# The drain of a pipelined decoder layer on one core: the order of the last sequence's norm, query product and router work changed, constant products cut from 15 to 6

## The edit

In the drain alone, the order changes on three engines. VectorE applies the second norm of the last sequence (`ln_apply(2, ...)`) ahead of the third norm's statistics of the sequence before it, and applies that sequence's third norm between the low parts of `xn2T` and `v2`. TensorE runs the query product before it turns the router rows, and the router product behind the scores; ScalarE's copy of the turned router rows moves behind the high part of the query. Of constant products, three ahead of the scores go away, five ahead of the turned probabilities become two, and four ahead of the values product become one. For the last sequence's choices, the difference of its two best logits (`gap`) is taken between the maxima and their indices, and no longer behind the one-hot sum.

```diff
--- before.py
+++ after.py
@@ -956,15 +956,13 @@
                 if f is not None:
                     pe.wait_ge(z_ready, f + 1)
                     turn_tiles(4, y).then_inc(zT_ps, 1)
-                if last_cross:
-                    turn_router_rows(b - 1, 0)
                 if b is not None:
                     if first(b):
                         pe.wait_ge(split_lo, N_DVE_SPLIT)
                     pe.wait_ge(xn2T_ready, b + 1)
                     by_feature(6, xn2T, xwq).then_inc(q_ps, 1)
                 if last_cross:
-                    router(b - 1, 1)
+                    turn_router_rows(b - 1, 0)
                 if f is not None:
                     if first(f):
                         score_weights()
@@ -976,10 +974,10 @@
                 if b is not None:
                     if not last_ffn:
                         pe.wait_ge(v2_ready, b + 1)
-                    if last_cross:
-                        keep_clock(2, 3)
                     pe.wait_ge(qT_hi, b + 1)
                     by_token(7, qT, ctx, qT_ready, b + 1).then_inc(score_ps, 1)
+                if last_cross:
+                    router(b - 1, 1)
                 def count_choices():
 
                     if a is not None:
@@ -1018,7 +1016,7 @@
                     pe.wait_ge(fT_ready, f * 4 + 2)
                     ffn_out(0, 0, FC // 2)
                 if last_cross:
-                    keep_clock(2, 5)
+                    keep_clock(2, 2)
                 if b is not None:
                     pe.wait_ge(pr_ready, b + 1)
                     turn_tiles(7, pr).then_inc(prT_ps, 1)
@@ -1052,7 +1050,7 @@
                 if f is not None and not last_ffn:
                     ffn_out(1, 0, 2)
                 if last_cross:
-                    keep_clock(2, 4)
+                    keep_clock(2, 1)
                 if b is not None:
                     pe.wait_ge(prT_hi, b + 1)
                     pe.wait_ge(v2_ready, b + 1)
@@ -1316,8 +1314,6 @@
                 if b is not None:
                     if not last_ffn:
                         values(b, 7)
-                if last_cross:
-                    copy_router_rows(b - 1, 0)
                 if f is not None:
                     act.wait_ge(zT_ps, f + 1)
                     copy(hT[0], bank(4)).then_inc(hT_hi, 1)
@@ -1331,6 +1327,7 @@
                         last = act.activation(qT[0][:, c, :], bank(6)[:, c, :], ACT.Identity, bias=bg_sb[:, c:c + 1])
                     last.then_inc(qT_hi, 1)
                 if last_cross:
+                    copy_router_rows(b - 1, 0)
                     own_rows(rows_cross)
                 if a is not None:
                     features(1)
@@ -1551,12 +1548,19 @@
 
             CHOICE_STEPS = 3
 
+            def choice_gap(r):
+                if not first(r):
+                    dve.wait_ge(egap_ready, r)
+                dve.tensor_tensor(gap[:, :], best[:, :, 1], best[:, :, 0], ALU.subtract).then_inc(gap_ready, 1)
+
             def choose(r):
 
                 for t in range(TS):
                     last = dve.max(best[:, t, :], logits[:, t, :])
                 last.then_inc(chosen, 1)
                 hold(dve, chosen, r * CHOICE_STEPS + 1)
+                if buffer_of(r) == 2:
+                    choice_gap(r)
                 for t in range(TS):
                     last = dve.max_index(best_at[:, t, :], best[:, t, :], logits[:, t, :])
                 last.then_inc(chosen, 1)
@@ -1629,6 +1633,11 @@
                     dve.tensor_reduce(nmax[:, g, :], ps[:, g, :].rearrange("p (h m) -> p h m", h=H), AX_X, ALU.max,
                                       negate=True).then_inc(nmax_ready, 1)
 
+                def router_rows(seq):
+                    if not first(seq):
+                        dve.wait_ge(rows_kept, seq)
+                    ln_apply(3, seq, lambda t: x_tile(seq, t), xn3, xn3_ready)
+
                 def hidden(g):
                     rest(fT[1][:, 2 * g:2 * g + 2, :], relu[:, g % 2], fT[0][:, 2 * g:2 * g + 2, :],
                          relu_ready, f * 4 + (g + 1), fT_ready)
@@ -1639,6 +1648,8 @@
                     ln_apply(1, f, lambda t: y[:, t, :], y, z_ready)
                 if b is not None:
                     rest(xn2T[1], bank(6), xn2T[0], xn2T_hi, b + 1, xn2T_ready)
+                if last_cross:
+                    router_rows(b - 1)
                 if b is not None:
                     if not last_ffn:
                         rest(v2[1], bank(7), v2[0], v2_hi, b + 1, v2_ready)
@@ -1699,10 +1710,8 @@
                 if r is not None:
                     hold(dve, chosen, (r + 1) * CHOICE_STEPS)
                     dve.tensor_tensor(oh[:, :, :], hot[:, 0], hot[:, 1], ALU.add).then_inc(oh_ready, 1)
-                    if not first(r):
-                        dve.wait_ge(egap_ready, r)
-                    dve.tensor_tensor(gap[:, :], best[:, :, 1], best[:, :, 0], ALU.subtract)\
-                        .then_inc(gap_ready, 1)
+                    if buffer_of(r) != 2:
+                        choice_gap(r)
                 if last_ffn:
                     rest(v2[1], bank(6), v2[0], v2_hi, b + 1, v2_ready)
                 if first(i):
@@ -1752,6 +1761,8 @@
                     for h in range(H):
                         dve.wait_ge(aT_ps, a * 4 + (h + 1))
                         dve.tensor_tensor(aT[:, h, :], ps[:, h, 0:ATW], mask[:, :], ALU.mult).then_inc(aT_ready, 1)
+                if last_ffn:
+                    ln_apply(2, f, lambda t: x_tile(f, t), xn2, xn2_ready)
                 if b is not None:
                     hold(dve, x2_ready, b + 1)
                     ln_stats(3, b, lambda t: x_tile(b, t))
@@ -1760,15 +1771,11 @@
                 if nxt is not None:
                     dve.wait_ge(xn_kept, nxt)
                     ln_apply(0, nxt, lambda t: x_tile(nxt, t), xn_next, xn_ready)
-                if last_ffn:
-                    ln_apply(2, f, lambda t: x_tile(f, t), xn2, xn2_ready)
                 for p in splits_of(i)[1:]:
                     for n in range(3):
                         part_rest(p, n)
-                if b is not None:
-                    if not first(b):
-                        dve.wait_ge(rows_kept, b)
-                    ln_apply(3, b, lambda t: x_tile(b, t), xn3, xn3_ready)
+                if b is not None and not last_ffn:
+                    router_rows(b)
                 if a is not None:
                     num = ps[:, 0:TS, 0:H * V1W].rearrange("p t (h d) -> p t h d", h=H)
                     dve.wait_ge(num_ps, a + 1)
```

## The program it belongs to

```python
x = x + attn_block(layernorm(x), ...)      # phi features, prefix sums, Wo, LN, relu FFN, 1024 wide
x = x + cross(layernorm(x), ctx)           # below
x = x + experts(layernorm(x), Wg, W1, W2, W3)

def cross(image_emb, text_emb):            # (16, 256, 256) each
    q = einsum('bsd,ed->bse', image_emb, Wq) + bq
    k = einsum('bsd,ed->bse', text_emb, Wk) + bk
    v = einsum('bsd,ed->bse', text_emb, Wv) + bv
    probs = softmax(einsum('bqd,bkd->bqk', q, k) * D ** -0.5)
    return einsum('bqk,bkd->bqd', probs, v)

def experts(xf):                           # xf: (4096, 256)
    logits = xf @ Wg.T                     # 16 experts
    topw, topi = top_k(softmax(logits), 2)
    topw = topw / topw.sum(axis=-1, keepdims=True)
    for e in range(16):
        h = silu(xf @ W1[e]) * (xf @ W3[e])        # 176 wide
        out += gate[:, e] * (h @ W2[e])
```

## The kernel as it stood

| | us |
|---|---|
| time, median of 3 runs | 822.67 (821.59 to 822.88) |
| the profiled execution, its own time | 823.12 |
| its span | 821.3 |

### One profiled run, no edit

The page is one execution under the profiler, slowest core; times in us unless marked ns, Lnnn a source line. Parts: engine busy times, 40 slices in busy tenths (PEclk is TensorE's granted clock), DMA queues, the critical chain, the costliest instruction groups (busy, mean ns, idle before and its releaser), DMA issues.

```text
span 821.3 us, 21021 instructions
## 1 busy us (share of the span) xinstructions
PE 798.6 (97%) x5949; PEld 758.3 (92%) x5950; DVE 598.0 (73%) x1722; ACT 432.8 (53%) x1185; POOL 396.8 (48%) x567
## 2 busy tenths in 40 slices
PE   9999999999999999999999999999988999999995
PEld 8898999999999999999999999999987799999994
DVE  4757777888787877878787778887675566666663
ACT  4473554637265463737355453726243267667673
POOL 3332134444534454454535444353435358787875
PEclk9999999999999999999999999999999999999997
DMA  8786573655739284564828375573499458777780
GB/s 266 256 290 233 194 256 120 244 204 193 256 125 308 81 281 161 201 242 160 280 95 309 108 254 175 187 263 127 156 425 368 146 106 134 127 132 128 131 132 2
DMA packets 105673, 161.19 MB, mean 196 GB/s; under 512 B 10672, under 2 KB 69616, under 8 KB 104752
## 3 DMA queue, kind: packets, MB, share of 16 engines
q1 hardware_dynamic: 79264, 115.33, 42.0%
q0 software_dynamic: 15792, 35.17, 17.2%
q10 hardware_dynamic: 10576, 10.19, 4.7%
HBM read 50.14 MB, written 112.47 MB: 198 GB/s over the span
## 4 chain that ended last, share of the span: by engine, by line
PE 82%; DVE 6%; ACT 6%; issue 3%; DMA 1%; SPq 1%; POOL 1%; POOLq 0%; DVEq 0%; ACTq 0%
PE ps L797 70%; PE ps L808 5%; PE ps L1037 3%; PE ps L1147 2%; PE ps L1169 2%; ACT fT_hi L1305 2%; ACT relu_v L1306 2%; ACT phi L1292 1%; DVE fT_lo L1508 1%; DVE snmax L1681 1%; DVE smax L1677 1%; DVE pr L1670 1%; DVE xn_attn L1501 0%; ACT pr L1351 0%; DVE stat L1490 0%
## 5 line engine op out<-in xcount | busy, mean ns | idle before, releaser
L788 POOL DMA_INDIRECT out<-narrow,sidx x79 | 122.4, 1549 | 46.1 <-DVE sidx L1886 20.7
L1220 ACT ACTIVATE xn3T<-ps 128x512 f32<-128x512 f32 x17 | 10.2, 597 | 138.8 <-PE ps L808 136.2
L797 PE MATMUL ps<-w_hi,fT_hi 128*128 128x256 f32 x256 | 79.8, 312 | 2.4 <-DVE fT_lo L1508 2.1
L1292 ACT ACTIVATE phi<-ps,nmax 128x128 f32<-128x128 f32 x256 | 73.4, 381 | 9.2 <-DVE nmax L1629 9.0
L1508 DVE TENSOR_TENSOR fT_lo<-relu_v,fT_hi 128x512 fp32r<-128x512 f32 x64 | 52.3, 818 | 33.2 <-ACT relu_v L1306 33.0
L797 PE MATMUL ps<-w_lo,fT_hi 128*128 128x256 f32 x256 | 72.3, 282 | 0.0
L797 PE MATMUL ps<-w_hi,fT_lo 128*128 128x256 f32 x256 | 72.2, 282 | 0.0
L1306 ACT ACTIVATE relu_v<-ps,b_sb 128x256 f32<-128x256 f32 x128 | 69.1, 540 | 0.0
L1305 ACT ACTIVATE fT_hi<-ps,b_sb 128x256 fp32r<-128x256 f32 x128 | 68.0, 531 | 1.5 <-PE ps L797 1.5
L605 POOL TENSOR_TENSOR veps<-mv,eps_ln 128x2 f32<-128x2 f32 x48 | 10.8, 225 | 118.4 <-DVE mv L1494 118.4
L797 PE MATMUL ps<-hT_hi,w_hi 128*128 128x256 f32 x256 | 67.2, 284 | 0.0
(11 more groups left out here) (300 smaller groups left out, 2744.6 us busy)
## 6 DMA issues: line engine op xcount, KB each, us to landing
expert_rows<-zero_rows SPq DMA_DIRECT2D x16, 4352.0 KB, 16.0
narrow<-expert_rows ACTq DMA_DIRECT2D x71, 136.0 KB
expert_up_hi<-X SPq DMA_DIRECT2D x16, 352.0 KB, 2.7
e_lo<-expert_up_lo POOLq DMA_DIRECT2D x2, 2816.0 KB, 12.8
e_hi<-expert_up_hi POOLq DMA_DIRECT2D x2, 2816.0 KB, 22.1
part_raw<-in_E SPq DMA_DIRECT2D x30, 176.0 KB
expert_up_lo<-part_raw SPq DMA_DIRECT2D x15, 352.0 KB, 3.1
X<-in_x SPq DMA_DIRECT2D x16, 256.0 KB
```

The source lines that it names most:

```text
L788: pool.indirect_dma_start(out_rows, bass.IndirectOffsetOnAxis(sidx[:, u:u + 1], 0), yg[:, u, :], None, bounds_check=NT * P - 1, oob_is_err ...
L797: return pe.matmul(out_, lhsT, rhs, start=start, stop=stop)
L1220: return act.activation(out_, in_, ACT.Copy)
L1292: last = act.activation(phi[:, g, h, :], ps[:, g, h * M:(h + 1) * M], ACT.Exp, bias=nmax[:, g, h:h + 1])
```

## On the chip

The edit hardly moved the run time (-0.24%).

| | before | changed |
|---|---|---|
| time, median of 14 runs each, us | 822.06 (821.05 to 823.5) | 820.35 (819.2 to 821.36) |
| ratio | | 0.9976, 95% interval 0.9968 to 0.9985 |
| span of the profiled execution, us | 821.3 | 818.7 |

The ratio is 2.0 us of 822, with an interval from 1.2 to 2.6. The medians lie 1.7 us apart.

A forecast was written before the change was run, and what follows sets the result against it. The prediction took the drain to be bound by a chain of single steps, not throughput. Terms of 0.85, about 0.5 and about 0.55 us summed to 1.9 us, giving 820.8 us, range 819.7 to 822.2.

The forecast's parts named there:

- three waits taken off a chain of single steps: In the drain, three steps of the last sequence shorten: second norm 0.85 us, scores about 0.5, values about 0.55.
- That the drain is bound by its chain: Drain: throughput bounds nothing; single steps of the last sequence wait on each other, so what leaves the chain leaves the time.
- The second norm 0.85 us forward: VectorE, last sequence: rstd is there at 611.31 us, norm applied only at 612.25; with 0.1 issue it moves forward 0.85.
- Scores 0.5 and values 0.55 us, by constant products no longer ahead of them: TensorE: products needing only the high part run during the wait for the low part; about 0.5 and 0.55 us.
- That the other sequence's norm and router product fall into slack: Drain: the other sequence's third norm and its router product fall into slack, leaving the sum at 1.9 us.
- The early gap hardly seen: Last choices: gates skip a 0.27 wait, last stores about 0.3 earlier; tile numbers shift by 1.8, so most isn't seen.
- The way to the other side, the clock: Clock falls earlier, GpSimd about 0.9 later holds up last root: 3 us back, 823.8 us; slower by over 0.2%: 0.04.

## Afterwards

### Why the prediction was right, and where it was not

The kernel was forecast 1.9 us faster, at 820.8 us from 822.67 (the median of the first three runs), by three waits taken off a chain of single steps. It became 0.9976 of the time before (0.9968 to 0.9985), 820.35 against 822.06 us. The main cause is that chain: from the first residual sum of turn 16, the fixed point that times are counted from, to the last residual sum it takes 16.65 us in place of 18.35, and 34.71 in place of 36.62 to the first load of an expert tile. Of the 1.70 us up to the last residual sum, about 1.1 come from the nine constant products taken away ahead of the scores and the values (1.10 with the old order, 1.17 with the new one), and the rest from the earlier norm and the new order (0.53 by themselves). What lies behind the first load takes 176.6 us in the changed kernel and 176.4 in the kernel before, so nothing was won there.

**That the drain is bound by its chain.** Right. With only the constant products cut, the maximum of the scores came 0.57 us earlier, and the last residual sum, the one-hot sum of the last choices and the first load all 1.10 to 1.12 earlier; the kernel took 0.9988 (0.9977 to 0.9998) of the time before.

**The second norm 0.85 us forward.** This step failed in its size. The norm itself moved by 0.83, but of that only 0.62 reached the query's low part. The sum left out the three constant products that stand ahead of the turning of this norm (its transposes on TensorE). Before, they ended under VectorE's delay. Now the norm ended at 3.90 us from the first residual sum and the turning started at 4.25, behind them, as these rows of the changed kernel show (the sum is at 607.35):

```profile
610.20 1.56 PE L797 MATMUL ps<-mask,ident 128*128 128x256 f32 x6
610.52 0.73 DVE L1498 TENSOR_SCALAR xn<-X,mv,rstd 128x256 f32<-128x256 f32 x2 [0.38 <-POOL rstd L607]
...
611.60 0.60 PE L808 MATMUL ps<-ident,xn 128*128 128x128 f32 x4
```

With one constant product there in place of three, the turning started at 3.96 and the low part of the turned norm came another 0.23 us earlier.

**Scores 0.5 and values 0.55 us, by constant products no longer ahead of them.** Right: 0.55 and 0.53. The products that need only the high part now run while VectorE writes the low part. At the scores either edit is enough: from the query's low part to the maximum of the scores it took 2.82 us before, 2.27 in the changed kernel, 2.26 with the constants cut alone and 2.37 with the new order alone. Ahead of the values the constant products must go: with the new order and all the old ones, the stretch from that maximum to the last residual sum grew from 6.04 to 6.59 us in place of falling to 5.51. With the new order alone the kernel took 0.9995 (0.9981 to 1.0009) of the time before, and with the constants cut alone 0.9988 (0.9977 to 0.9998).

**That the other sequence's norm and router product fall into slack.** Right for the new order, where VectorE's third norm ran behind the low part of the turned second norm (`xn2T_lo`). GpSimd's stores of the other sequence did come 0.94 us later against the fixed point, as the prediction had feared, but the last of them was issued by 624.31 us, ahead of the last root at 626.53. The slack is a real condition: with the second norm moved and nothing else, TensorE still turned the other sequence's rows ahead of the query product, waited over 2 us for them, and the kernel was slower, 1.0015 (1.0003 to 1.0027).

**The early gap hardly seen.** The prediction had the last stores 0.3 us earlier by the difference (`gap`) taken early, and most of that unseen. Taken ahead of the indices it delays the one-hot sum, a price that I had left out: from the last residual sum to the one-hot sum it is 8.55 to 8.56 us in the four traces with the late gap, and 8.63 in the changed kernel and with one constant ahead of the turn, so 0.08 (the other two early ones, 8.70 and 8.76, have the lowered clock in between). The last stores go 0.3 us earlier, as forecast; the tile numbers, which were to move by 1.8, moved by 1.62. In the trace the first load moved by 0.29 more than the tile numbers did, though I had said that most of it would not show. The difference is in the sync engine's reads of the tile numbers. Kernel before, then changed kernel, from the chains of waits:

```profile
643.29 0.56 SPq L522
```

```profile
640.77 0.28 SPq L522
```

These are GpSimd's memsets behind the last store, before and changed:

```profile
642.86 0.54 POOL L777 MEMSET narrow<- 128x512 f32 x1
639.91 0.55 POOL L777 MEMSET narrow<- 128x512 f32 x1
```

In the kernel before, the memset ends (643.40) while the read is under way. In the changed kernel it has ended (640.46) before the read starts. A memset alone doesn't make a read longer: the changed kernel's first read (639.95 to 640.43) lies wholly inside the memset and takes 0.48, as much as the first read of the kernel before, and with the gap put back the second read takes 0.28 though nearly all of it lies inside the memset. The reads under which the memset ends are long: 0.55 in place of 0.28 with fewer constants alone, 0.63 in place of 0.48 with the new order and the old constants, and 0.50 and 0.52 in place of 0.26 for a later read with the gap put back and with the norm first alone. With one constant ahead of the turn no read lies across the memset's end, and the first load follows the tile numbers by 2.74 us, as in the changed kernel (2.73), not by the 3.02 of the kernel before. So the read became shorter by where it happened to fall, and why the end of a memset goes with a longer read stays open. There are long reads elsewhere too: 0.68 to 0.70 for the first read with the norm first alone, with the gap put back and with five constant products in place of nine behind the last counts, where GpSimd starts its last store under it.

The closeness of the number is in part luck: the errors of the terms, 0.2 too much for the norm, 0.08 for the gap left out and 0.3 too little behind it, cancel to 1.91 us at the first load, against 1.9 in the sum.

**The way to the other side, the clock.** That fewer constant products let the clock fall earlier didn't come about in the trace of the changed kernel: the granted clock was 1.00 until 633 us, and then at 0.50 for about as long as before. But the danger is near. In the trace with two more constant products taken away, ahead of the turning of the second norm, the clock went to 0.50 at 613 us under the query product, which cost 1.2 us against a gain of 0.23, and the kernel took 0.9988 (0.9977 to 0.9999) of the time before. So the three constant products left out of the sum above may well not be free gain left behind: with all three, no trace of the new order has the clock lowered through or behind the 1.41 us wait for `xn2T_lo`. One trace with one of them doesn't prove that they hold it. The Trainium skill, in TensorE: Matmul & The Clock Gate, Part 1, has the clock at half rate, 1.2 GHz, unless recent activity releases it. By that rule, a cut of constant products can cost more than they took; the windows with 0.50 agree.

### What to carry to other kernels

Constant products that keep the clock are work on an in-order queue: put them where the next real product can't start yet, and never between an operand that is ready and its first product. Count each one against the wait that it covers, and look at the granted clock in the stretch behind every one that you take out, since here nine could go for a gain of 1.1 us, and in the one trace without the next two the first load came 0.9 later. When a late chain is shortened in one place, move whatever stood in the slack too; the same early norm was worth 0.6 us with its neighbours reordered and cost over a microsecond alone.

### What the runs showed of the hardware

- The same instruction stream doesn't meet the same clock in every execution. The 18 passes of constant products behind the last counts took 5.82 us in three of the seven traces that have 18, 5.72 and 6.18 in two, and 4.13 in the other two, in which the granted clock stayed at 1.00 there. The changed kernel and the one with five constants behind the last counts are the same up to these counts, and the clock went to 0.50 at 633 us in the one and at 630 in the other. The Trainium skill, in TensorE: Matmul & The Clock Gate, Part 1, says that the point at which the clock rises from its lower level differs from run to run; these traces show the same of the point at which it falls.
- The clock fell to 0.50 without a long stop. With one constant product ahead of the turning of the second norm, TensorE was busy 0.58, 0.58 and 0.01 us in the three microseconds from 610 on, with no wait over 1.41 us; in the changed kernel, with 1.00, 0.20 and 0.39 us in the three from 611 on, it stayed at 1.00. Each is one trace.
- Indirect stores to DRAM took 2.48 us to land, from the start of the last one's issue, in one trace and 3.07 in another, of kernels with the same stores.
- SyncE's second read of a tile number took 0.55 to 0.56 us in the two traces in which GpSimd's memset ended under it, and 0.28 in the other six; where its start or middle lay under a read, the read was not longer. That the end of the memset is the cause was not isolated.
